# First quantised pieces widened on VectorE, the first roots' waits shortened, group 1's weights centred behind the first normalisations

## What was changed

VectorE widens pieces 0 to 3 itself, ahead of the residuals of group 0's weights, and GpSimd no longer does. GpSimd's second root no longer waits for the first normalisation, and the roots behind it wait for one normalisation fewer. Group 1's weights are summed between the two normalisations of unit 0, where before they were summed ahead of both; the centring of their first eleven blocks comes behind both.

```diff
+            def widen_first(m):
+
+                _, _, y, to = input_part(m)
+                dve.wait_ge(xq_grid, m + 1)
+                dve.tensor_scalar(to, y.rearrange("p (k t) -> p k t", k=to.shape[1]), 1.0 / GRID, None, ALU.mult).then_inc(xq_ready, 1)
+
...
             centre_weights(0, 0, (0, 1, 2, 3) + later_blocks(0))
             quantise_in(0, 4)
+            for m in range(4):
+                widen_first(m)
             weights_lo(0, 0, 2)
...
+            normalise_q(0, 0, 0, early_banks[0][0])
+            normalise_kv(0, 0, 0, early_banks[0][1])
             for k in range(KT):
                 sum_weights(1, k)
-            centre_weights(1, 0, (0, 1, 2, 3) + later_blocks(1))
-            normalise_q(0, 0, 0, early_banks[0][0])
-            normalise_kv(0, 0, 0, early_banks[0][1])
-            centre_weights(1, 1, (0, 1, 2, 3))
             normalise_q(0, 0, 1, early_banks[1][0])
             normalise_kv(0, 0, 1, early_banks[1][1])
+            centre_weights(1, 0, (0, 1, 2, 3) + later_blocks(1))
+            centre_weights(1, 1, (0, 1, 2, 3))
             ctx_rest(2)
...
             centre_first()
-            for m in range(4):
-                widen_in(m)
             row_power(2)
...
             power(0, 0)
-            pool.wait_ge(normkv_done, 1)
             power(0, 1)
             wp_hi(0, 0, 0)
             wp_hi(0, 0, 1)
             heads_hi(0, 0, 0)
-            pool.wait_ge(normkv_done, 2)
+            pool.wait_ge(normkv_done, 1)
             power(1, 0)
...
-            pool.wait_ge(normkv_done, 3)
+            pool.wait_ge(normkv_done, 2)
             power(1, 1)
```

## What the kernel has to compute

```python
def _div_clamp_fp8(x, scale):
    y = jnp.clip(x.astype(jnp.float32) / scale, -FP8_MAX, FP8_MAX)
    y = y.astype(jnp.bfloat16).astype(jnp.float32)
    return _fp8_roundtrip(y)
def _fp8_linear_pertensor(x, wq, w_scale, in_scale):
    xq = _div_clamp_fp8(x, in_scale)
    return jnp.einsum('bsi,oi->bso', xq * in_scale, wq) * w_scale
...
ln_out = _ln(hidden_states, ln_w, ln_b)
q = _fp8_linear_pertensor(ln_out, wq, wq_scale, q_in_scale).reshape(b, s, g, hpg, d)
q = _ln(q, qln_w, qln_b)
k = _fp8_linear_pertensor(ln_out, wk, wk_scale, k_in_scale).reshape(b, s, g, d)
k = _ln(k, kln_w, kln_b)
v = _fp8_linear_pertensor(ln_out, wv, wv_scale, v_in_scale).reshape(b, s, g, d)
core = _gqa(q, k, v).reshape(b, s, nh * d)
...
catq = _div_clamp_fp8(cat, proj_smooth)
return jnp.einsum('bsi,oi->bso', catq, wproj) * (proj_in_scale * proj_w_scale)
```

## The kernel as it stood

| what | us |
|---|---|
| time, median of 3 (lowest to highest) | 700.87 (699.86 to 701.37) |
| span of the profiled execution | 698.4 |
| TensorE busy | 640.8 (92%) |
| VectorE busy | 600.3 (86%) |
| ScalarE busy | 550.0 (79%) |
| GpSimd busy | 464.4 (67%) |
| VectorE's four residuals of group 0's weights | 15.79, 2.48 long |
| TensorE's first projection begins, after 6.83 idle | 21.31 |
| TensorE's first turn of heads begins, after 2.96 idle | 34.54 |
| TensorE's first scores begin | 38.87 |

### Profiler output for the unedited kernel

The page is one execution under the profiler, slowest core; times in us unless marked ns, Lnnn a source line. Parts: engine busy times, 40 slices in busy tenths (PEclk is TensorE's granted clock), DMA queues, the critical chain, the costliest instruction groups (busy, mean ns, idle before and its releaser), DMA issues. The chain is left out here.

```text
span 698.4 us, 14919 instructions
## 1 busy us (share of the span) xinstructions
PE 640.8 (92%) x4548; PEld 586.4 (84%) x4549; DVE 600.3 (86%) x1387; ACT 550.0 (79%) x1927; POOL 464.4 (67%) x646
## 2 busy tenths in 40 slices
PE   1579999999999999999999999999998569999994
PEld 0578899999999999999999999999977457888883
DVE  7787899999989999998999999888898777777772
ACT  5787889988998999899899989988874145566671
POOL 4777777688677768867776886787664425554542
PEclk9969999999999999999999999999999569999998
DMA  7101101021020101102000110100098402333232
GB/s 224 61 1 52 41 1 31 2 61 32 1 61 2 31 1 62 31 1 61 1 32 1 54 44 1 61 1 1 1 376 317 159 30 47 53 53 52 46 42 26
DMA packets 35509, 37.72 MB, mean 54 GB/s; under 512 B 2704, under 2 KB 30352, under 8 KB 35440
## 3 DMA queue, kind: packets, MB, share of 16 engines
q1 hardware_dynamic: 31024, 30.84, 13.3%
q0 software_dynamic: 4416, 6.03, 5.4%
HBM read 31.62 MB, written 5.24 MB: 53 GB/s over the span
## 5 line engine op out<-in xcount | busy, mean ns | idle before, releaser
L1433 POOL TENSOR_SCALAR shared<-shared,rsum 128x256 f32<-128x256 f32 x256 | 143.5, 572 | 55.6 <-DVE rsum L995 50.6
L698 ACT ACTIVATE shared<-s,nmax 128x256 f32<-128x256 f32 x256 | 122.2, 498 | 23.2 <-DVE nmax L990 23.1
L1427 POOL TENSOR_TENSOR rstd<-rstd,half 128x7 f32<-128x7 f32 (+1 forms) x64 | 87.9, 1374 | 5.3
L990 DVE TENSOR_REDUCE nmax<-s 128x2 f32<-128x512 f32 x128 | 86.5, 678 | 2.8 <-PE s L379 2.6
L1000 DVE TENSOR_TENSOR pt_lo<-t,pt_hi 128x512 fp32r<-128x512 f32 x124 | 84.1, 678 | 1.9 <-ACT pt_hi L706 0.9
L706 ACT CAST pt_hi<-t 128x512 fp32r<-128x512 f32 x124 | 74.0, 597 | 9.8 <-PE t L394 7.3
L714 ACT ACTIVATE shared<-route_bank,head_w 128x512 f32<-128x512 f32 (+1 forms) x124 | 81.5, 689 | 0.0
L394 PE MATMUL t<-ident,shared 128*128 128x128 f32 x496 | 75.8, 276 | 5.8 <-POOL shared L1433 2.5
L985 DVE TENSOR_TENSOR qk_lo<-shared,qk_hi 128x512 fp32r<-128x512 f32 x96 | 78.2, 814 | 2.5 <-POOL qk_hi L1444 1.4
L335 PE MATMUL pj_a<-w_ring,xq 128*128 128x256 f32 x488 | 72.7, 292 | 6.8 <-POOL xq L1509 6.8
L1984 DVE TENSOR_TENSOR w_lo<-expert_w,w_hi 128x1024 fp32r<-128x1024 f32 x46 | 56.3, 1225 | 25.8 <-ACT w_hi L1861 25.1
(11 more groups left out here) (271 smaller groups left out, 1933.4 us busy)
## 6 DMA issues: line engine op xcount, KB each, us to landing
expert_w<-in_w SPq DMA_DIRECT2D x24, 512.0 KB, 8.9
spare<-in_wT SPq DMA_DIRECT2D x19, 256.0 KB, 3.0
wp_raw<-in_wpT SPq DMA_DIRECT2D x16, 256.0 KB, 3.0
spare<-in_wkvT SPq DMA_DIRECT2D x16, 128.0 KB, 3.2
spare<-in_wT SPq DMA_DIRECT2D x9, 128.0 KB, 3.4
spare<-in_x SPq DMA_DIRECT2D x1, 1024.0 KB, 5.9
x_hat<-acc SPq DMA_DIRECT2D x1, 1024.0 KB, 4.7
out<-spare SPq DMA_DIRECT2D x1, 1024.0 KB, 6.9
```

Source lines behind the costliest of these rows:

```text
L698: e = act.activation(probs[:, st, h * S:(h + 1) * S], s_bank[st][:, h * S:(h + 1) * S], ACT.Exp, bias=nmax[:, st, h:h + 1], accum_out=psum ...
L990: dve.tensor_reduce(nmax[:, st, :], s_bank[st][:].rearrange("p (h t) -> p h t", h=2), AX, ALU.max, negate=True).then_inc(max_done, 1)
L1427: pool.tensor_tensor(rstd[:, st, c], rstd[:, st, c], half[:, c], ALU.pow).then_inc(rstd_ready, 1)
L1433: m = pool.tensor_scalar(probs[:, st, c], probs[:, st, c], rsum[:, st, h:h + 1], 1.0, ALU.mult, ALU.mult)
```

## Timing with the edit

Run time went up by 0.59%.

The changed kernel takes 705.12 us (median of six; 702.67 to 705.24) against 700.46 us. The ratio is 1.0059 with a 95% interval of 1.0044 to 1.0074: about 4.1 us slower (the medians differ by 4.7). The profiled execution has a span of 703.4 us against 698.4.

The account below looks back on a forecast made before the run. TensorE was taken to bound the kernel, but a VectorE, GpSimd and ScalarE chain its first 45 us. The affine 1.3 us later, less about 0.2 absorbed, gave +1.1 us: 702.0 us, range 700.0 to 703.7.

Parts of the forecast that it names:

- VectorE's four widenings take 1.5 us, and the first projection starts 1.6 us earlier: Start of kernel: widenings at about 0.4 us each on VectorE, 1.5 us in all; first projection 1.6 us earlier, a lead mostly evaporating.
- The first root comes at about 27: GpSimd: the next four pieces come later, at about 24.4 instead of 23.57; the root behind them at about 27, not 26.58.
- The second normalisation begins at about 32.4, the first affine at 36.9: VectorE's second normalisation at about 32.4 instead of 33.80, winning 1.4 us; ScalarE's first affine at 36.9 instead of 35.54.
- ScalarE's casts hold up the affine, and this sets the loss: ScalarE's two casts, 1.27 us, precede the affine and need seven blocks' centring, about 1.9 us, now behind the second normalisation.
- The first scores are 1.3 us late, and about 0.2 us of that is absorbed: First scores, widenings behind them and later roots follow the affine, 1.3 us later; about 0.2 us absorbed, leaving +1.1 us.
- The strongest way to the other side: an early root, and the earlier projections keep the clock up: GpSimd's root at 25.5, affine at about 35.3, TensorE's clock kept up through the following gap: about 699.3 us; faster 0.15.

## Afterwards

### Why the prediction was wrong in its size

The forecast was slower, by 1.1 us, at 702.0 us; its likeliest outcome, at 0.47, was a time within 0.2%, with 0.38 for slower. Measured were 4.1 us by the ratio and 705.12 us, above its range of 700.0 to 703.7.

**The main cause.** VectorE's new order puts eleven centrings of group 1's weights between the second normalisation and the first heads' split. TensorE, which before waited 0.17 us for the first scores, waits 2.58 us, and its clock falls: the first scores and the projection behind them take 4.22 us instead of 2.73, at a granted clock of 0.60 instead of 1.00. The value projection then starts 4.56 us late, 3.07 for the later scores and 1.49 for the clock. ScalarE's copy of its result stands in order ahead of the next scalings of the input, and behind those the widenings and the probabilities follow, so the delay is handed on: at the normalisation of unit 2 it is still 4.45 us (64.76 against 60.31), and at the last one of attention 4.62 (513.71 against 509.09).

Runs show both halves. With VectorE's old order put back and the rest of the change kept, the time was 0.9992 of the kernel before. The new order alone cost 1.0041, with the first scores only 0.77 us late; when TensorE repeated a projection in the gap, at the same order, the ratio was 0.9994 and the stretch ran at full clock. Such a filling took the whole change from 1.0059 to 1.0019. And with all eight first pieces widened on VectorE, the first scores started 0.75 us earlier than in the kernel before, at half clock, and the kernel was still slower, at 1.0022.

The Trainium skill, in "TensorE: Matmul & The Clock Gate", section "HAM oscillation — how this bites in real kernels", says of a loop of matmuls that the wait for a DMA between two bursts throttles the engine again, so that the next burst starts at the low clock. The trace agrees, here for waits for VectorE: 0.50 in the burst behind an idle time of 3.09 us.

**Point by point.**

- *VectorE's four widenings take 1.5 us, and the first projection starts 1.6 us earlier.* The widenings took 1.42. The projection started 1.10 us earlier, at 20.21 against 21.31, in a profile whose VectorE was 0.44 us late (12.23 against 11.79) before the change acted; in the profile with the gap filled it started at 19.72, 1.59 earlier.
- *The first root comes at about 27.* It came at 29.39. In that profile GpSimd's variance of the last rows, an instruction on four numbers a partition that stands ahead of the root, took 2.50 us instead of 0.32, ending when VectorE's unbroken run of work ended (24.51 + 0.42 = 24.93, against 22.49 + 2.50 = 24.99). In the profile of the changed kernel with the gap filled it took 0.34 and the root came at 27.37, close to the forecast. The difference is about 1.5 us on the root, if each is counted from the variance's start: 29.09 - 22.49 = 6.60 against 27.07 - 21.99 = 5.08.
- *The second normalisation begins at about 32.4, the first affine at 36.9.* 34.30 and 38.52 in the profile of the change; 32.27 and 36.49 in the one with the gap filled and the root in time, whose first scores were 1.03 us late. The sum came out within 0.4 us for an execution with the root in time.
- *ScalarE's casts hold up the affine, and this sets the loss.* Only half of it. With the casts moved behind the affines the first affine started 3.23 us earlier, the first scores 0.38, and the ratio stayed at 1.0060. VectorE's own queue, up to 39.61, ends as late as the path through ScalarE.
- *The first scores are 1.3 us late, and about 0.2 us of that is absorbed.* This is the step that failed: it had no term for TensorE's clock behind the longer wait. The delay was not absorbed, it grew, by 1.49 us in the profile of the change and by 2.09 with the new order alone, since it became idle time of TensorE ahead of work that then ran at the low clock. With the gap filled the change cost some 1.3 us by its ratio, close to the forecast's 1.1.
- *The strongest way to the other side: an early root, and the earlier projections keep the clock up.* With all eight pieces widened on VectorE the root came early, at 25.41, and the first scores 0.75 us before their old start. The clock did the opposite, 0.50 behind that gap.

**What stays open.** How often the variance on four numbers takes 2.5 us: it did in two of five profiles in which VectorE widened the first pieces, and the times of the changed kernel, 702.67 to 705.24, can't be told apart by it without a profile of each. So of the 4.1 us, the share of this delay is known for the profiled execution only. Filling the gap gained 2.8 and 3.3 us where the stretch itself became shorter by 1.49 and 2.20; the intervals leave room for the smaller numbers, and no run says where the rest comes from.

### What to carry to other kernels

When work is moved behind a first result to make an engine free sooner, look at what the next engine does while it waits: a wait ahead of a burst on TensorE can cost its own length and then a slower burst, and a view of the granted clock over the same work, before and after, shows it at once. Fill an engine's wait with the work that is at hand; here the old order had group 1's sums and centring in VectorE's wait for the first root.

### What the runs showed of the hardware that was not expected

TensorE's clock at the first scores was 1.00 of full speed behind idle times of 0.17, 0.22 and 1.12 us, and 0.50 to 0.60 behind 2.58 to 4.13 us. In the kernel before, the second scores, behind an idle time of 2.39 us, already ran at 0.50. With repeated passes of a projection in the wait the first scores ran at 1.00; the passes themselves cost little: with 24 extra matmuls in the new order alone the ratio was 0.9994.

A GpSimd instruction on 128x4 took 0.32 to 0.35 us in six profiles and 2.50 in two, though VectorE's stream beside it was nearly the same; in the two long ones it ended 0.05 and 0.06 us after VectorE's run of back-to-back instructions did. The Trainium skill, in "SBUF — State Buffer", section "Who interferes with whom", says that VectorE and GpSimd share a pair of ports, that VectorE's two-port modes contend for it, and its instructions with two SBUF inputs where GpSimd reads SBUF, and that the loser is blocked fully. The trace fits such a block, 2.50 us against 0.32, but here it would have lasted over several VectorE instructions and not one. No run tests the ports as its cause.
